# Octonion gate and up with three products per pair of outputs

### Which function is being tuned?

```python
def oct_ternary_linear(xp, W):
    Wq = ternary_dequant(W)
    M = jnp.einsum('jik,jod->koid', S_OCT, Wq)
    return jnp.einsum('...id,koid->...ko', xp, M)
B, T, D = x.shape
xp = x.reshape(B, T, 8, D // 8)
gate = oct_ternary_linear(xp, w_gate).reshape(B, T, -1)
up = oct_ternary_linear(xp, w_up).reshape(B, T, -1)
h = jax.nn.silu(gate) * up
hp = h.reshape(B, T, 8, h.shape[-1] // 8)
out = oct_ternary_linear(hp, w_down).reshape(B, T, D)
```

### What does the change do?

The 1360 outputs are put in another order: eight main chunks of 128 outputs (the first 128 of each of the eight output parts) and three chunks of what is left. The main chunks are taken in pairs, k and k + 4. Per pair, and for gate and up each, three products of four matmuls are formed in place of four products of four matmuls: one on the condition itself (or a copy with its halves exchanged), one on sums and one on differences of the condition's parts. The first product is copied by ScalarE from PSUM to SBUF; VectorE adds the third and the second to it, each from a bank of its own. The silu then reads SBUF. A main slot holds gate or up of one pair.

Sums and differences are made once per tile, by two VectorE instructions, a ScalarE copy and a GpSimd subtraction, and the exchanged copies by four VectorE copies per group. The weights of the three products are made during the first phase. The first 128 rows of the down weights are written in place without DMA. The mixing matrices and the bias rows of layer 1 have one buffer in place of two. The slot tables have new numbers, layer 3's `gu` and `out` have entries of their own, and these come at the head of a slot.

```diff
@@ the matmuls of a slot
+            def three(u, f):
+
+                k, up, q = main_of(u, f)
+                g, cols, w = UNITS[u][0], columns(u), main[up]
+
+                def product(bank, n, right):
+                    for c in range(2):
+                        for s in range(2):
+                            ins = nc.tensor.matmul(bank[:, cols], w[:, n, k, c, :], right(c, s), start=c + s == 0,
+                                                   stop=c + s == 2)
+                    return ins
+
+                pe.wait_ge(s_fl, GT * g + GT)
+                if f == 0:
+                    wait(pe, s_silu, F1C * u)
+                else:
+                    pe.wait_ge(s_copied, q)
+                if any(CROSSED[k, c] for c in range(2)):
+                    pe.wait_ge(s_crossed, g + 1)
+                product(hid_bank[0], 0, lambda c, s: h.crossed[s][:, c, cols] if CROSSED[k, c] else cT[s][:, g % 2, c, cols]
+                        ).then_inc(s_first, 1)
+                if f == 0:
+                    wait(pe, s_h32, F1C * u)
+                else:
+                    wait(pe, s_added1, 2 * q - 1)
+                product(hid_bank[1], 2, lambda c, s: form[s][:, 2 * FORM[k, c] + c, cols]).then_inc(s_third, 1)
+                wait(pe, s_added1, 2 * q)
+                if u > 0:
+                    pe.wait_ge(s_cread, conds_before(SECOND + START[u] + f))
+                product(third_bank(u), 1, lambda c, s: form[s][:, 2 * (1 - FORM[k, c]) + c, cols]).then_inc(s_second, 1)
@@ VectorE
+            def forms(w):
...
+                nc.vector.tensor_tensor(v[:, 0:2, :], v[:, 0:2, :], v[:, 2:4, :], ALU.add).then_inc(s_sum1, 1)
+                dve.wait_ge(s_sum1, w + 1)
+                nc.vector.scalar_tensor_tensor(out=v[:, 2:4, :], in0=v[:, 2:4, :], scalar=-2.0, in1=v[:, 0:2, :],
+                                               op0=ALU.mult, op1=ALU.add).then_inc(s_diff, 1)
...
+            def add(u, f):
...
+                dve.wait_ge(s_copied, q + 1)
+                dve.wait_ge(s_third, q + 1)
+                if up:
+                    wait(dve, s_hl1, F1C * u + max(2 * k - 1, 0))
+                nc.vector.tensor_tensor(outs[0], hid_bank[1][:, cols], outs[1], ALU.add).then_inc(s_added1, 1)
+                dve.wait_ge(s_second, q + 1)
+                nc.vector.tensor_tensor(outs[1], third_bank(u)[:, cols], outs[1], ALU.add).then_inc(s_added1, 1)
+
+            def multiply(u, f):
+                k, up, q = main_of(u, f)
+                cols = columns(u)
+                if up:
+                    for which in range(2):
+                        dve.wait_ge(s_added1, 2 * q + which + 1)
+                        dve.wait_ge(s_silu, F1C * u + 2 * k + which + 1)
+                        nc.vector.scalar_tensor_tensor(out=h32[:, which, cols], in0=h32[:, which, cols],
+                                                       scalar=h.tern[:, 1:2], in1=side[which][:, cols], op0=ALU.mult,
+                                                       op1=ALU.mult).then_inc(s_h32, 1)
@@ ScalarE
+            def first_out(u, f):
...
+                nc.scalar.copy((h32[:, 1, cols] if up else side[1][:, cols]), hid_bank[0][:, cols]).then_inc(s_copied, 1)
@@ VectorE, order within a slot
+                for _, w in due(slot, "gu"):
+                    gate_up(w)
+                for _, w in due(slot, "out"):
+                    down3(w)
                 for _, w in due(slot, "scales"):
                     scales(w)
+                if f is not None and f < MAIN_SLOTS:
+                    add(u, f)
                 for _, w in due(slot, "turn"):
                     turned(w)
                 for _, w in due(slot, "last"):
                     inter_turned(w)
+                if f is not None and f < MAIN_SLOTS:
+                    multiply(u, f)
                 for _, w in due(slot, "inter"):
                     inter_scale(w)
```

More of the change, by code:

```diff
@@ L65, with part_of, rest_pieces, three_products @@
 PART, SIGN = octonion_table()
+REST = OH - P
+MAIN = HK * P
+RESTS = HK * REST
+def part_of(e):
+    return e // 2 + 4 * (e % 2)
 def rows_of(f):
     return min(P, F1 - f * P)
-def pieces(part):
+def rest_pieces():
     out = []
     for i in range(HK):
[L79 to L83, removed]
+        lo = 0
+        while lo < REST:
+            f = MAIN + i * REST + lo
+            k = min(REST - lo, P - f % P)
+            out.append((i, lo, f, k))
             lo += k
     return out
+def three_products():
+    weights, crossed, form = {}, {}, {}
+    for k in range(4):
+        for c in range(2):
+            signs = []
+            for half in range(2):
+                i = 2 * c + half
+                j, j2 = k ^ i, k ^ i ^ 4
+                signs.append((j, j2, SIGN[j][i], SIGN[j2][i + 4], SIGN[j2][i], SIGN[j][i + 4]))
+            kinds = [p * t for _, _, p, q, r, t in signs]
+            crossed[k, c] = kinds[0] != kinds[1]
+            thirds = []
+            for half, (j, j2, p, q, r, t) in enumerate(signs):
+                assert PART[j][2 * c + half] == k and PART[j2][2 * c + half] == k + 4 and p * q * r * t == -1
+                if crossed[k, c] and half == 1:
+                    weights[k, c, half] = ((j2, q), (j, t)), (j2, r), (j, p)
+                    thirds.append(int(p * t == 1))
+                else:
+                    weights[k, c, half] = ((j, p), (j2, r)), (j, t if p * t == -1 else -p), (j2, q if q * r == -1 else -q)
+                    thirds.append(int(q * r == 1))
+            assert thirds[0] == thirds[1]
+            form[k, c] = thirds[0]
+    return weights, crossed, form
+WEIGHTS, CROSSED, FORM = three_products()
 SIZE = {F32: 4, I32: 4, F16: 2, BF16: 2}
@@ L126 @@
 BANKS = 8
+MAIN_SLOTS = 8
 F0S = 2 * P
@@ L170, in allocate @@
     both = Room(nc, max(first.at, second.at))
+    conv_at = both.at
     h.conv = both.take("conv_steps", [P, STEPS, 2, C], F16)
+    over = Room(nc, conv_at)
+    h.emap = over.take("expert_map_rows", [P, NR], I32)
+    h.emapf = over.take("expert_map_f", [P, NR], F32)
+    assert over.at <= both.at
     h.b1 = both.take("b1", [P, F0C], F32)
@@ L176, in allocate @@
     h.x3b = opening.take("x_shifted_first", [P, 2, JB, XW], F16)
-    h.gate = both.take("oct_gate", [P, KD, F1], F16)
-    h.up = both.take("oct_up", [P, KD, F1], F16)
+    h.main = [both.take(f"oct_{s}_main", [P, 3, 4, 2, P], F16) for s in ("gate", "up")]
+    h.rest = [both.take(f"oct_{s}_rest", [P, KD, RESTS], F16) for s in ("gate", "up")]
     h.down = both.take("oct_down", [P, F1C, D], F16)
@@ L197, in allocate @@
     h.rowb2 = second.take("row_bias2", [P, GR], F32)
+    h.side = [h.b2, second.take("side1", [P, GR], F32)]
     second.at = max(second.at, hidden_end)
@@ L340, in chunk_of, with main_slots_before @@
     return u, f if f < F1C else None
-ROUNDS_END = max(PLAN["last"]) + 1
+def main_slots_before(slot):
+    return sum(min(max(slot - at, 0), MAIN_SLOTS) for at in START)
+ROUNDS_END = max(PLAN["out"]) + 1
 MIXES = sorted([(START[g - 1] + OFFSETS[g - 1]["mix1"][t], 1, GT * g + t) for g in range(1, GROUPS) for t in range(GT)]
@@ L347 @@
 MIX.update({(1, t): GT * L0G + t for t in range(GT)})
+MIX_KEY = {m: key for key, m in MIX.items()}
 OUTS = sorted([(slot, 1, w) for slot, keys in PLAN["down1"].items() for _, w in keys]
@@ L351 @@
 SMALL = {key: i for i, key in enumerate(key for slot in sorted(PLAN["small"]) for key in PLAN["small"][slot])}
+MIX1_LAST = {g: START[g - 1] + OFFSETS[g - 1]["mix1"][GT - 1] for g in range(1, GROUPS)}
 DOWN_SLOT = {w: slot for slot, keys in PLAN["down1"].items() for _, w in keys}
@@ L399, in layers @@
             h.xb, h.xs, h.x3, h.mixt, h.rowb, h.cT, h.c32, h.h32, h.hid, h.hid1)
-        silu = h.b2
+        main, rests, side, form = h.main, h.rest, h.side, h.form
         s_const, s_zero = sem("s_const"), sem("s_zero")
@@ L742, in weight_high, with place_upper @@
                 nc.scalar.activation(outs[0], src, ACT.Copy, scale=WS).then_inc(s_wh, 1)
-            def place_odd(m, part):
+            def place_upper(m, part):
                 been_freed(act, f"T{m}b")
[L747 to L754, removed]
+                k, c = divmod(part, 2)
+                for n, (j, sign) in enumerate(WEIGHTS[k, c, 1][1:]):
+                    nc.scalar.mul(main[m][64:P, 1 + n, k, c, :], h.T[64:P, j, 0:P], float(sign))
+                j = part
+                for i in range(1, HK, 2):
+                    k = PART[j][i]
+                    ins = nc.scalar.mul(rests[m][64:P, i // 2, k * REST:(k + 1) * REST], h.T[64:P, j, P:OH],
+                                        float(SIGN[j][i]))
+                if part == HK - 1:
                     ins.then_inc(s_placed[1], 1)
@@ L849, in mixed, with silu_main, hidden_high @@
                                ).then_inc(s_ch, 1)
+            def forms(w):
+                g, t = divmod(w, GT)
+                act.wait_ge(s_diff, w + 1)
+                forms_read(act, g)
```

(128 more changed lines are left out.)

170 lines of the change are left out of this document (110 added, 60 removed).

### What did one profiled run look like?

One profiled execution on the slowest core, in us unless ns is written; L12 is line 12 of the kernel. 1 busy time (PEld: TensorE's weight loads), 2 busy tenths in 40 slices (PEclk: granted clock), 3 DMA queues, 4 the chain that ended last, 5 costly groups with the idle time before them and its releaser, 6 DMA issues.

```text
span 1605.5 us, 25734 instructions
## 1 busy us (share of the span) xinstructions
PE 1523.9 (95%) x10506; PEld 809.0 (50%) x10506; DVE 657.5 (41%) x1363; ACT 530.8 (33%) x910; POOL 731.4 (46%) x663
## 2 busy tenths in 40 slices
PE   6989999999999999999999999999999999999884
PEld 5444444545545454554444455555545555565641
DVE  4332113243322441521132336456463656555655
ACT  3223111131311111111142435455453545453633
POOL 2433223324233332333334356566565656564553
PEclk9999989999999999999999999999999999999986
DMA  8431304123040222307040001020111110000000
GB/s 248 109 95 60 94 27 124 35 77 81 1 134 15 86 54 67 82 1 205 23 109 1 17 1 25 16 56 16 42 24 40 32 40 16 16 22 16 14 14 33
DMA packets 107516, 87.08 MB, mean 54 GB/s; under 512 B 51057, under 2 KB 83425, under 8 KB 107400
## 3 DMA queue, kind: packets, MB, share of 16 engines
q1 hardware_dynamic: 100199, 82.47, 17.9%
q10 hardware_dynamic: 7200, 2.97, 0.7%
HBM read 57.08 MB, written 26.94 MB: 52 GB/s over the span
## 4 chain that ended last, share of the span: by engine, by line
PE 82%; DVE 6%; ACT 5%; DMA 2%; POOL 2%; issue 2%; SPq 1%; ACTq 0%; POOLq 0%; DVEq 0%
PE hidden_bank L1743 14%; PE outs_bank L1754 10%; PE outs_bank L1549 8%; PE outs_bank L1550 8%; PE outs_bank L1551 8%; PE hidden_bank L1549 7%; PE hidden_bank L1550 6%; PE hidden_bank L1551 6%; PE aux_bank L1584 4%; PE outs_bank L1839 2%; PE aux_bank L1549 1%; PE aux_bank L1551 1%; PE aux_bank L1550 1%; DVE abs_max L1381 1%; PE aux_bank L1543 1%
## 5 line engine op out<-in xcount | busy, mean ns | idle before, releaser
L1099 POOL TENSOR_TENSOR hidden_low<-hidden,hidden_high 128x512 f16<-128x512 f32 x128 | 154.4, 1207 | 492.6 <-DVE hidden_high L1524 492.6
L975 ACT ACTIVATE hidden<-hidden_bank,b 128x512 f32<-128x512 f32 x128 | 88.0, 687 | 589.5 <-PE hidden_bank L1551 589.1
L1549 PE MATMUL hidden_bank<-condT_high,w_high 128*128 128x512 f16 x512 | 198.1, 387 | 4.4 <-DVE w_low L1172 4.4
L1550 PE MATMUL hidden_bank<-condT_low,w_high 128*128 128x512 f16 x512 | 198.2, 387 | 0.0
L1551 PE MATMUL hidden_bank<-condT_high,w_low 128*128 128x512 f16 x512 | 197.8, 386 | 0.0
L1524 DVE CAST hidden_high<-hidden 128x512 f16<-128x512 f32 x128 | 57.8, 452 | 336.9 <-ACT hidden L975 336.9
L1549 PE MATMUL outs_bank<-w_high,hidden_high 128*128 128x512 f16 x512 | 194.7, 380 | 0.0
L1550 PE MATMUL outs_bank<-w_low,hidden_high 128*128 128x512 f16 x512 | 194.3, 379 | 0.0
L1551 PE MATMUL outs_bank<-w_high,hidden_low 128*128 128x512 f16 x512 | 194.1, 379 | 0.0
L1063 POOL TENSOR_TENSOR hidden_low<-hidden,hidden_high 128x512 f16<-128x512 f32 (+3 forms) x99 | 104.1, 1051 | 181.0 <-ACT hidden_high L909 181.0
L1743 PE MATMUL hidden_bank<-condT_high,oct_gate 128*128 128x512 f16 (+3 forms) x396 | 137.9, 357 | 8.1 <-ACT b_rows L896 7.1
(11 more groups left out here) (291 smaller groups left out, 2745.4 us busy)
## 6 DMA issues: line engine op xcount, KB each, us to landing
x_between<-x SPq DMA_DIRECT2D x8, 1024.0 KB, 4.3
x<-x_between SPq DMA_DIRECT2D x8, 1024.0 KB, 5.2
out<-x SPq DMA_DIRECT2D x32, 256.0 KB, 2.0
x<-in_x SPq DMA_DIRECT2D x7, 1024.0 KB, 5.3
row_bias<-cond_bias SPq DMA_DIRECT2D x22, 256.0 KB, 4.0
stage<-in_L_ffn_inter_w SPq DMA_DIRECT2D x8, 512.0 KB, 6.3
stage<-in_L_ffn_output_w SPq DMA_DIRECT2D x8, 512.0 KB, 7.8
x_shifted<-x_padded_high SPq DMA_DIRECT2D x30, 130.0 KB, 2.5
```

What stands on the lines that cost most here:

```text
L975: nc.scalar.activation(h32[:, f % 2, :], hid_bank[f % 2][:, :], ACT.Gelu_apprx_tanh, bias=h.b1[:, f:f + 1], scale=1.0 / WS).then_inc(s_act ...
L1099: nc.gpsimd.tensor_tensor(hid[1][:, f % 3, :], h32[:, f % 2, :], hid[0][:, f % 3, :], ALU.subtract).then_inc(s_hl0, 1)
L1549: nc.tensor.matmul(out_ap, left[0], right[0], start=start and k == 0, stop=False)
L1550: nc.tensor.matmul(out_ap, left[0], right[1], start=False, stop=False)
```

### What were the times without the change?

| what | value |
|---|---|
| median of three runs | 1605.77 us |
| profiled execution, its own time | 1607.62 us |
| span of the profiled execution | 1605.5 us |
| TensorE (PE) busy | 1523.9 us, 95% |
| VectorE (DVE) busy | 657.5 us, 41% |
| ScalarE (ACT) busy | 530.8 us, 33% |
| GpSimd (POOL) busy | 731.4 us, 46% |
| PE's share of the chain that ended last | 82% |

### What was predicted before the run?

TensorE was taken to set the pace in the second phase (busy 98.55 of 100 us). Saved matmuls 48 us, minus 14 us of waits, minus 6 us for the half units, gave 28 us less: 1578 us, range 1554 to 1602.

### Faster or slower?

Slower: a run takes 2.0% more time than it did.

The kernel after takes 1636.57 us (median of four runs, 1633.84 to 1639.69), the kernel before 1604.37 us beside it: a ratio of 1.0202, with a 95% interval of 1.0181 to 1.0224. It is slower by 32 us. Its profiled execution took 1637.61 us, with a span of 1635.8 us.

What follows compares the result with a forecast made beforehand.

Steps and rivals of the forecast that it cites:

- 32 matmuls fewer per unit, 6.9 us, 48 us in seven units: Second phase, TensorE: 12 matmuls instead of 16 per output pair save 6.9 us per unit, 48 us over seven full units.
- VectorE gets 14 us more per unit, which fits on average: Full units: added VectorE work, including some 3 us of sums and differences, makes it busy about 63 of 81 us.
- A charge of 2 us of waits per full unit: Main slots: TensorE waits for the previous slot's copy and two adds, charged 2 us per full unit, 14 us total.
- 1.7 us of cover: Main slots: two products, 1.7 us, were to cover TensorE's wait for the previous slot's copy and two adds.
- The half units get no gain and cost 6 us more: Two half units: TensorE already idles there, so no gain, and 6 us charged for the longer chain through VectorE.
- The added work of the first phase is hidden: First phase: the work there was claimed to be hidden, with no term in the sum.
- The rival that was named, every main slot 1.2 us behind because VectorE is the limit, 1635 us: 64 main slots: in-order VectorE limits, 77 us of waits against 48 gained, 1635 us; chance of slower 0.14.

### Why was the prediction wrong?

The main cause of the 32 us: in most full units TensorE now runs through the first six of 15 slots faster than the other engines make what it needs next, and waits for it, mostly at one place. In five of the seven full units it waits 9.0 us for VectorE's routing result of layer 2 (56.3 us in seven waits, one of them in a half unit), and behind each 9.0 us it runs at half clock for 1.9 us. That is more than the 6.9 us that the missing matmuls save, and such a unit went from 90.9 to 95.8 us. The first full unit lost 4.8 us in other waits, for which the trace shows no releaser.

Three things make up the 9.0 us. In the kernel before, the result was there 35.4 us after the beginning of the unit and was asked for at 39.3 us, a lead of 3.9 us. First, the new table asks for it one slot earlier; that alone, in the kernel before, moved the question to 35.1 us and made the whole kernel 7.6 us longer by the medians. Second, the shorter slots and the rest of the new order bring TensorE there at 28.9 us, 6.2 us earlier still: 24 of the unit's 32 missing matmuls, 5.2 us, lie ahead of this place, and their saving ends in the wait. Third, the result comes 2.5 us later, at 37.9 us: up to it VectorE is busy 32.5 us, where it was 24.7.

No one of them is the cause by itself. With the transposes put back one slot, the kernel took 1612.65 us, and new waits came up for a ScalarE copy and for VectorE; with them two slots later it took 1646.57 us. With the two adds cut to one column it took 1607.42 us, and two thirds of the wait stayed. With the adds cut and the transposes put back one slot it took 1601.05 us, no measurable difference from the kernel before, and TensorE waited for GpSimd. With GpSimd's subtractions for the low part cut to one column it took 1610.8 us. In each of these runs TensorE still waited for another engine in these slots, and none was clearly faster than the kernel before. Whether some table of slots gives the 48 us that the missing matmuls of seven units come to was not tried.

Point by point:

- *32 matmuls fewer per unit, 6.9 us, 48 us in seven units.* The matmuls did go, at 0.216 us each, as TensorE's 288 fewer instructions and the timeline show. The step held as work, not as time.
- *VectorE gets 14 us more per unit, which fits on average.* Mis-sized. From 51 us in a unit of 90.9 us it rose to 76 us in one of 95.8 us: 25 us more. The adds were sized well (0.69 us each, 16 per unit). The sums and differences take eight times 0.9 us, 7 us where 3 were put; the four exchanged copies, 3.5 us, were left out; and operations on SBUF alone last longer when GpSimd is at work. The 3 us fit the sums and differences without that: the 12 of 32 beside which no GpSimd instruction was at work took 0.40 to 0.43 us each.
- *A charge of 2 us of waits per full unit.* This is the step that failed. The runs showed 9.0 us of wait and 1.9 us at half clock in five of the seven. The wait was looked for at the copy and the adds of the slot before, with 1.7 us of cover, and there TensorE waited 1.0 us per unit. That the added work is bunched where VectorE has layer 2's routing was said, but the routing was not priced as something that TensorE waits for. It was not asked what else TensorE needs from VectorE at a fixed slot, and how long before the question that was ready: 3.9 us in the kernel before, by rows of its own trace, where the missing matmuls of the seven slots ahead come to 6.0 us. That the new table asks a slot earlier was not priced either.
- *The half units get no gain and cost 6 us more.* Too pessimistic: from the first half unit's beginning to the end the kernel before took 183.1 us and the kernel after 179.1 us.
- *The added work of the first phase is hidden.* Open. The full units began 4.0 us later in the profiled execution of the kernel after (814.6 us in place of 810.6), but in the five runs that changed only the second phase of the kernel after they began at 810.2 to 814.8 us.
- *The rival that was named, every main slot 1.2 us behind because VectorE is the limit, 1635 us.* Its time is within 2 us of the measured one, by luck. Its picture was not what happened: most of the loss stands in one wait per unit. That VectorE's work is not the limit by itself is shown by the cut adds, with which two thirds of that wait stayed.

### What carries over to other kernels?

Ahead of a place where the busiest engine takes something from another engine, a saving on it is worth no more than the lead that this result has there, as long as the result does not come earlier too. Before pricing such a change, read from the trace of the kernel before when each result that the engine waits for is ready and when it is asked for; here a lead of 3.9 us stood against 6.0 us of matmuls saved ahead of it. Here every engine works its list in order, and where one wait was mended another came up, so price the whole table of slots and not one wait.

### What did the runs show of the hardware?

An operation of VectorE with both inputs in SBUF can last several times as long as it needs when GpSimd is at work. A product of 128 x 60 numbers took 0.19 us with GpSimd's subtractions cut to one column and 0.99 us in the mean with them: there it began 0.24 us after one of these subtractions had begun, and ended 0.08 us after its end, in all five units looked at. The products of two 128 x 512 tiles in SBUF, in the main slots, took 0.74 us where no GpSimd instruction was at work beside them (18 of 34 between 1000 and 1400 us) and 1.13 us in the mean elsewhere. The adds with one operand in PSUM kept 0.69 us throughout. The Trainium skill, page "SBUF — State Buffer", section "Who interferes with whom", says that a VectorE instruction with two SBUF inputs contends with a GpSimd instruction that reads SBUF, and that the lock on the ports they share is exclusive; these rows agree. Here this touched the path that sets the end: with GpSimd's subtractions cut, four routing steps took 3.2 us less per unit, and 26 us of the kernel's time came back, 16 of them in the wait for the routing.

TensorE's granted clock was at its lower level behind each 9.0 us wait: in the unit shown it was 0.50 from 1204 to 1208 us, with TensorE idle since 1198.6 us, and the matmuls behind the wait stood 0.43 us apart for 3.84 us, then 0.216 us again.
